# Twelve expert tiles chosen from counts in front of batch 11, the late tile table in pieces, and two row columns moved to ScalarE

### Which function is being tuned?

```python
x = x + attn(layernorm(x), Wq, bq, Wk, bk, Wv, bv, Wo, bo)    # T = 256, C = 128, rotary Q and K
h = layernorm(x)                                              # 4096 tokens of 128
w, ind = top_k(h @ Wr, 2); w = softmax(w)                     # 8 experts
for e in range(8):                                            # hidden size 512
    out += combine[:, e, None] * (gelu(h @ W1[e] + b1[e]) @ W2[e] + b2[e])
x = x + out
```

### Which lines change?

Twelve tiles are now chosen from the counts in front of batch 11. They are full tiles: the counts are divided by 256 and rounded down, so that no padding is needed. A table of their own is made on VectorE at the end of step 15, and SyncE loads the first six once the scatters of batches 0 to 10 have landed. TensorE, ScalarE and GpSimd wait for the early table alone, and the unrolled head of the expert stage grows from 6 to 12 tiles (four turns of the loop in place of five). The table of the other 27 tiles is made in pieces, one behind each of the head's tiles on VectorE. The 24 unread matmuls go.

The weights' split moves: in the attention loop ScalarE makes two high parts per turn and VectorE one low part, and the other low parts stand in steps 16 and 17 (four in each). Two columns of the rows, the result's number and the first expert, are written by ScalarE. The reciprocal of the softmax sum moves from the front of VectorE's step to the step before, in front of the rotary addition.

```diff
-EXPERT_UNROLL, EXPERT_HEAD = 6, 6
+EXPERT_UNROLL, EXPERT_HEAD = 6, 12
+EARLY, EARLY_BATCHES = 12, 11
...
-        WEIGHT_STEPS = {2: range(0, 1), 3: range(1, 2), 4: range(2, 3), B: range(3, 6), B + 1: range(6, 8)}
+        HIGH_STEPS = {2: (0,), 3: (1,), 4: (2,), B - 1: (13,), B: (14, 15)}
+        LOW_STEPS = {2: (0,), 3: (1,), 4: (2,), B: (8, 9, 10, 11), B + 1: (12, 13, 14, 15)}
+        LOOP_WEIGHTS = 3
...
+            sp.wait_ge(early, EARLY_STEPS)
+            for par in range(2):
+                sp.wait_ge(scat[par], 16 * NT * TOPK * len(range(par, EARLY_BATCHES, 2)))
+            for c, r in enumerate(load_registers(sp, early_rows[:, 0, 0:EU], SLOT_ROWS - TR)):
                 load_tile(0, c, r)
+            sp.wait_ge(tab, 1)
+            for e, r in enumerate(load_registers(sp, tail_i[:], (E - 1) * REGION + TOK)):
+                sp.dma_start(slots[bass.ds(r, TR), :]...)
+            for c, r in enumerate(load_registers(sp, early_rows[:, 1, 0:EU], SLOT_ROWS - TR)):
+                load_tile(0, EU + c, r)
+            sp.wait_ge(tab, TAB_STEPS)
...
+                if isinstance(i, int) and c == EARLY_BATCHES + 1:
+                    pe.wait_ge(early, 1)          # in transpose_xn2
...
+                if not isinstance(i, int):        # positions
+                    mm = nc.tensor.matmul(ps_early, ones_b, seen[:, par, 0, :], start=True, stop=True)
...
-            pe.wait_ge(scat_written, 1)
-            for _ in range(WARM):
-                mm = nc.tensor.matmul(bank[0][:, 0:TR], whl[:, 0, 0:P], whl[:, 0, 0:TR], start=True, stop=True)
-            mm.then_inc(warm_mm, 1)
-
-            pe.wait_ge(tab, TAB_STEPS)
+            pe.wait_ge(early, EARLY_STEPS)
...
-            parts = [(row_sum_inverse, -2), (residual, -2), ...,
-                     (rows_result, -3), (denominator, -3), (rows_first_expert, -3), ...]
+            parts = [(residual, -2), ..., (denominator, -3), ..., (row_sum_inverse, -1),
+                     (add_rope, 0), (seen_before_next, -3)]
...
+                    if c == B - 1:
+                        early_table_ends()
+                        early_table_tiles()
+                        early_table_rows()
+                elif c % 2 == 1:
+                    weights_low(i + LOOP_WEIGHTS)
...
-            dve.wait_ge(scat_written, 1)
-            for n in range(E, 2 * E):
-                weights_low(n)
...
                 if has(i, c, TILES):
                     results(i, c)
                     split_hidden(i, c)
+                if isinstance(i, int):
+                    table_part(c)
+                    due_part(c)
...
+                nc.scalar.copy(rows[:, par, :, RES], cf_sb[:, bass.ds(CF_RES + NT * q, NT)]).then_inc(row_res, 1)
...
+                nc.scalar.copy(rows[:, par, :, FIRST], topi[:, par, :, 0]).then_inc(row_first, 1)
...
-            for n in range(sum(map(len, WEIGHT_STEPS.values())), 2 * E):
-                weights_high(n)
```

More of the change, by code:

```diff
@@ L58 @@
 NORM_PIECES = ((0, 1), (1, 2), (2, 4), (4, 8), (8, 12), (12, B))
-EXPERT_UNROLL, EXPERT_HEAD = 6, 6
+EXPERT_UNROLL, EXPERT_HEAD = 6, 12
+EARLY, EARLY_BATCHES = 12, 11
+assert EARLY <= (EARLY_BATCHES * SEQ * TOPK - E * (TR - 1)) // TR and EARLY == EXPERT_HEAD
 EXPERT_TURNS = (TILES - 1 - EXPERT_HEAD) // EXPERT_UNROLL
@@ L158, in block_kernel @@
         ends = sb("ends", [P, E], F32)
[L159 to L164, removed]
+        LATE = TABLE - EARLY
+        early_i = sb("early_i", [P, E], I32)
+        early_nt = sb("early_nt", [P, E], I32)
+        early_upto = sb("early_upto", [P, E, E], F32)
+        early_ends = sb("early_ends", [P, E], F32)
+        early_begins = sb("early_begins", [P, E], F32)
+        early_capped = sb("early_capped", [P, E], F32)
+        early_past = sb("early_past", [P, EARLY, E], F32)
+        early_pastn = sb("early_pastn", [P, EARLY, E], F32)
+        early_done = sb("early_done", [P, EARLY], F32)
+        early_first = sb("early_first", [P, EARLY], F32)
+        early_tile = sb("early_tile", [P, EARLY], F32)
+        early_rows = sb("early_rows", [1, 2, 8], I32)
+        minus_used = sb("minus_used", [P, E + 1], F32)
+        late_nt = sb("late_nt", [P, E], F32)
+        late_step = sb("late_step", [P, E], F32)
+        past = sb("past", [P, LATE, E], F32)
+        pastn = sb("pastn", [P, LATE, E], F32)
+        expf = sb("expf", [P, LATE], F32)
+        tile_first = sb("tile_first", [P, LATE], F32)
+        donef = sb("donef", [P, LATE], F32)
+        tile0 = sb("tile0", [P, LATE], F32)
         tile_expert = sb("tile_expert", [P, TABLE], F32)
-        tile_row = sb("tile_row", [1, TABLE], I32)
+        tile_row = sb("tile_row", [1, LATE], I32)
         ahead_rows = sb("ahead_rows", [1, GROUPS - 1], I32)
@@ L242, in block_kernel @@
         crow_ok = sem("crow_ok")
-        whi_ok = sem("whi_ok")
+        whi1_ok = sem("whi1_ok")
+        whi2_ok = sem("whi2_ok")
         wlo_ok = sem("wlo_ok")
@@ L297, in block_kernel @@
         scat = [sem("scat0"), sem("scat1")]
-        res0 = sem("res0")
-        scat_written = sem("scat_written")
+        row_first = sem("row_first")
         warm_mm = sem("warm_mm")
+        early = sem("early")
         cnt_mm = sem("cnt_mm")
@@ L362, in experts @@
         def experts(eng, part, i):
+            if part != "head":
+                eng.wait_ge(tab, TAB_STEPS)
             cells, first = {"head": (head_experts[:], 0),
@@ L640, in up @@
                     pe.wait_ge(wlo_ok, E)
+                    pe.wait_ge(rope_k_ok, B)
+                    pe.wait_ge(v_ok, B)
+                if isinstance(i, int) and c == 1:
+                    pe.wait_ge(exp_ok, B)
+                    pe.wait_ge(pT_ok, B)
                 pe.wait_ge(ld_xt[c % EU], 16 * (i + c // EU + 1))
@@ L656, in down @@
                     pe.wait_ge(b2_rows, 48)
+                    pe.wait_ge(x1_ok, B)
+                if isinstance(i, int) and c == 1:
+                    pe.wait_ge(x2T_ok, B)
+                    pe.wait_ge(topi_ok, B)
+                    pe.wait_ge(slotb_ok, B)
                 pe.wait_ge(hlo_ok, j + 1)
@@ L793, in rows_low @@
                                         ALU.subtract).then_inc(row_lo, 1)
[L795 to L799, removed]
             def weights_low(n):
[L803 to L806, removed]
+                if isinstance(n, int) and n >= E:
+                    dve.wait_ge(whi2_ok, n - E + 1)
+                else:
+                    dve.wait_ge(whi1_ok, n + 1)
+                at = bass.ds(n * H, H)
+                nc.vector.scalar_tensor_tensor(out=whl[:, 1, at], in0=wf[:, at], scalar=WS, in1=whl[:, 0, at],
+                                               op0=ALU.mult, op1=ALU.subtract).then_inc(wlo_ok, 1)
             def top_values(i, c):
@@ L953, in split_b2, with early_counts @@
                 nc.vector.tensor_tensor(b2_part[:, 2, :], b2_rest[:, 0, :], b2_part[:, 1, :], ALU.subtract).then_inc(b2_ok, 2)
[L955 to L964, removed]
+            def early_counts():
+                nc.vector.tensor_copy(early_i[:], ps_early).then_inc(early, 1)
@@ new lines, in early_table_ends @@
+            def early_table_ends():
+                dve.wait_ge(early, 1)
+                nc.vector.tensor_scalar(early_nt[:], early_i[:], TR.bit_length() - 1, None,
+                                        ALU.logical_shift_right).then_inc(early, 1)
+                dve.wait_ge(early, 2)
+                nc.vector.tensor_tensor(early_upto[:], early_nt[:].unsqueeze(1).to_broadcast([P, E, E]),
+                                        cf_sb[:, CF_TRI:CF_TRI + E * E].rearrange("p (a b) -> p a b", a=E),
+                                        ALU.mult).then_inc(early, 1)
+                dve.wait_ge(early, 3)
+                nc.vector.tensor_reduce(early_ends[:], early_upto[:], AX.X, ALU.add).then_inc(early, 1)
@@ new lines, in early_table_tiles @@
+            def early_table_tiles():
+                tiles = cf_sb[:, CF_TILE:CF_TILE + EARLY]
+                dve.wait_ge(early, 4)
+                nc.vector.tensor_tensor(early_begins[:], early_ends[:], early_nt[:], ALU.subtract).then_inc(early, 1)
+                nc.vector.tensor_tensor(early_past[:], tiles.unsqueeze(2).to_broadcast([P, EARLY, E]),
+                                        early_ends[:].unsqueeze(1).to_broadcast([P, EARLY, E]), ALU.is_ge).then_inc(early, 1)
+                nc.vector.tensor_scalar(early_capped[:], early_ends[:], float(EARLY), None, ALU.min).then_inc(early, 1)
+                dve.wait_ge(early, 6)
+                nc.vector.tensor_reduce(tile_expert[:, 0:EARLY], early_past[:], AX.X, ALU.add).then_inc(early, 1)
+                nc.vector.tensor_tensor(early_pastn[:], early_past[:], early_nt[:].unsqueeze(1).to_broadcast([P, EARLY, E]),
+                                        ALU.mult).then_inc(early, 1)
+                dve.wait_ge(early, 7)
+                nc.vector.scalar_tensor_tensor(out=minus_used[:, 0:E], in0=early_begins[:], scalar=float(EARLY),
```

(109 more changed lines are left out.)

135 lines of the change are left out of this document (38 added, 97 removed).

### Where does the old version spend its time?

The page is one execution under the profiler, slowest core; times in us unless marked ns, Lnnn a source line. Parts: engine busy times, 40 slices in busy tenths (PEclk is TensorE's granted clock), DMA queues, the critical chain, the costliest instruction groups (busy, mean ns, idle before and its releaser), DMA issues.

```text
span 276.1 us, 8375 instructions
## 1 busy us (share of the span) xinstructions
PE 221.1 (80%) x2153; PEld 190.4 (69%) x2154; DVE 231.7 (84%) x996; ACT 169.4 (61%) x489; POOL 174.6 (63%) x172
## 2 busy tenths in 40 slices
PE   7686886899989898753078999999999999999600
PEld 2465765777777777642046989899898998999500
DVE  3878999999999999987975878878788787888683
ACT  3223864677777676664706768778677686777630
POOL 6423155777777677787700578777777878777740
PEclk9959999999999999965569999999999999999975
DMA  7999701111111111111444475544544444419868
GB/s 203 317 352 298 217 22 40 42 41 40 40 49 40 49 40 40 49 42 53 115 122 73 68 109 93 109 98 106 107 105 89 92 92 95 95 51 323 284 184 247
DMA packets 50756, 31.95 MB, mean 116 GB/s; under 512 B 35401, under 2 KB 43986, under 8 KB 50610
## 3 DMA queue, kind: packets, MB, share of 16 engines
q1 hardware_dynamic: 41536, 20.03, 29.3%
q0 software_dynamic: 4544, 9.48, 11.5%
q10 hardware_dynamic: 4658, 2.23, 2.9%
HBM read 12.99 MB, written 14.70 MB: 100 GB/s over the span
## 4 chain that ended last, share of the span: by engine, by line
issue 27%; DVE 21%; POOL 19%; PE 17%; DMA 8%; SPq 4%; ACT 2%; POOLq 1%; DVEq 0%; ACTq 0%
POOL ybuf L1386 17%; PE bank L503 5%; DVE nmax L767 3%; DMA x_sb<-x 2%; DVE st L716 2%; PE bank L519 2%; DVE rope_a L752 2%; DVE rope_b L752 2%; PE bank L572 2%; DVE topi L823 2%; SPq L422 2%; DVE x_sb L782 1%; DMA wf<-ybuf 1%; PE bank L542 1%; DMA slots<-pads 1%
## 5 line engine op out<-in xcount | busy, mean ns | idle before, releaser
L1386 POOL DMA_INDIRECT ybuf<-ys,dest x78 | 87.2, 1117 | 40.8 <-issue 24.8
L1283 ACT ACTIVATE hid<-bank,b1c 128x256 f32<-128x256 f32 x156 | 61.1, 474 | 38.4 <-PE bank L649 36.4
L1353 POOL DMA_INDIRECT slots<-rows,slot x64 | 64.4, 1007 | 28.1 <-DVE slot L914 14.1
L667 PE MATMUL bank<-whl,hhl 128*128 x312 | 57.9, 220 | 0.0
L668 PE MATMUL bank<-whl,hhl 128*128 x312 | 57.7, 219 | 0.0
L666 PE MATMUL bank<-whl,hhl 128*128 x312 | 57.6, 220 | 0.0
L1104 DVE SCALAR_TENSOR_TENSOR hhl<-hid,hhl 128x1024 f16<-128x1024 f32 x39 | 47.8, 1225 | 1.3
L647 PE MATMUL bank<-xtT,whl 128*128 128x256 f16 x156 | 42.6, 273 | 4.4 <-DMA xtT<-slots 2.7
L1102 DVE TENSOR_SCALAR hhl<-hid 128x1024 f16<-128x1024 f32 x39 | 27.1, 695 | 19.0 <-ACT hid L1283 19.0
L649 PE MATMUL bank<-xtT,whl 128*128 128x256 f16 x156 | 42.5, 273 | 0.0
L648 PE MATMUL bank<-xtT,whl 128*128 128x256 f16 x156 | 42.5, 273 | 0.0
(11 more groups left out here) (152 smaller groups left out, 495.4 us busy)
## 6 DMA issues: line engine op xcount, KB each, us to landing
wf<-w SPq DMA_DIRECT2D x1, 2048.0 KB, 9.9
wf<-ybuf SPq DMA_DIRECT2D x4, 512.0 KB, 5.0
wf<-ybuf SPq DMA_DIRECT2D x8, 256.0 KB, 3.7
out<-x_sb ACTq DMA_DIRECT2D x8, 256.0 KB, 2.8
ybuf<-ys,dest POOLq DMA_INDIRECT x78, 2.5
pads<-padt SPq DMA_DIRECT2D x1, 1064.0 KB, 9.3
slots<-pads SPq DMA_DIRECT2D x8, 133.0 KB, 3.3
slots<-rows,slot POOLq DMA_INDIRECT x64
```

The source lines that it names most:

```text
L667: nc.tensor.matmul(ps, hh, lo, start=False, stop=False)
L1283: op = nc.scalar.activation(hid[:, c % 2, k, :], ps_h[c % 2][k], ACT.Gelu, bias=b1c[:, bass.ds(e, 1), k], scale=1.0 / (XS * WS))
L1353: nc.gpsimd.indirect_dma_start(slots, bass.IndirectOffsetOnAxis(slot[:, par, a, k:k + 1], 0), rows[:, par, a, :], None, **({"engine_sem": ...
L1386: nc.gpsimd.indirect_dma_start(ybuf, bass.IndirectOffsetOnAxis(dest[:, c % EU, a:a + 1], 0), ys[:, c % 3, a, :], None).then_inc(st_y[c % E ...
```

### What were the times without the change?

| | |
|---|---|
| time, median of 3 runs | 279.31 us (278.95 to 280.05) |
| the profiled execution: time, span | 277.91 us, 276.1 us |
| TensorE busy | 221.1 us (80%) |
| VectorE busy | 231.7 us (84%) |
| ScalarE busy | 169.4 us (61%) |
| GpSimd busy | 174.6 us (63%) |
| TensorE's busy tenths in 40 slices of 6.9 us | 7686886899989898753078999999999999999600 |
| granted TensorE clock in the same slices | 9959999999999999965569999999999999999975 |

### What was expected?

VectorE was taken to bound the attention stage, and no engine's useful work the stretch between stages. The terms -12.8 + 1.5 + 1.5 + 0.5 - 0.7 gave -10 us, so 269.2 us, 266 to 273 us in 8 of 10 cases.

### Did it help?

The kernel now needs 2.7% less time.

The changed kernel takes 271.66 us, the median of four runs (270.75 to 273.76), against 279.40 us before (278.95 to 280.05; 279.31 us was the median of the first three). The medians differ by 7.7 us. The ratio is 0.973 with a 95% interval of 0.967 to 0.979, so it is faster by 2.7%. Its profiled execution took 271.33 us with a span of 269.4 us, 6.7 us under the 276.1 us of before.

What follows compares the result with a forecast made beforehand.

Steps and rivals of the forecast that it cites:

- 12.8 us go: Between the stages: with the early table the first up projection follows the final counts at once, saving 12.8 us.
- The low clock: Start of the expert stage: the first tiles run at TensorE's low clock, losing an estimated 1.5 us.
- The attention stage, net 1.5 us slower: Attention stage on VectorE: 4.5 us saved, against added low parts, early table and a bubble; net 1.5 us slower.
- the columns and the reciprocal: Attention stage: VectorE loses two small operations and the reciprocal wait, about 0.3 us per batch, 4.5 us in all.
- the low part: Attention loop: VectorE gains five low parts of the weights' split at 0.61 us each, 3 us.
- the early table and the bubble: End of the attention stage: 1.5 us for the early table on VectorE and about 1 us for a bubble.
- The bubble: Step 15: TensorE's transpose waits for the copy of the early counts, about 1 us.
- The expert stage, near zero: Expert stage: 0.5 us lost to the late table's pieces, some 0.7 us regained by one loop turn fewer.
- the late table's pieces: Expert stage: pieces behind the first tiles roughly fill VectorE's spare time, costing 0.5 us.
- a loop turn less: Expert stage: one loop turn fewer gives back some 0.7 us.
- The strongest way to slower: Attention stage: ScalarE's added 0.9 us per batch lengthens every batch, costing 14 us, time near 283 us; slower: chance 0.04.

### Why the prediction came out as it did

The forecast was 269.2 us, 10 us less than before, within 266 to 273 us. The time is 271.66 us: the right way and in the range, with about three quarters of the gain. Several terms of the sum missed, and some of the misses cancelled, as told below.

The main cause of the measured outcome is the early choice of the first twelve tiles. Before, 12.80 us passed from the final counts to the first up projection, in which the table was made, eight padding DMAs were issued and the first tile was loaded; after, it is 1.41 us. With the early table and all else kept, but the first load put back behind the padding and the complete table, the stretch is 13.44 us again and the kernel takes 284.93 us, 2.1% more than the kernel before. The moves of the weights' parts do not shorten it by themselves.

In the kernel before, the making of the table was not what ended last in that stretch:

```profile
136.72 0.15 DVE L1051 COPY tail_rows<-tile_row 1x8 int32<-1x8 int32 x1
...
142.09 1.30 SPq L437 DMA_TRANSPOSE xtT<-slots  x1
```

The first line completes the tables of experts and rows, the second is the first load, 5.2 us later; the last padding DMA was issued at 138.69 us and landed at 141.94 us. So a faster table alone would not have brought the first load forward. Full tiles from eleven batches need neither the padding nor the last rows, and that let the load go early. How much each of the two would have been worth by itself was not tested.

**"12.8 us go" was a step that failed in size.** The prediction let the first up projection follow the final counts at once. It saw what stood in front of it on other engines and not what TensorE itself had to do: load twelve registers with the tiles' experts. The trace has this only as 1.22 us of idle time with nothing to end it. With the register loads put in front of the counts' matmul the stretch from the counts to the first up projection was 0.32 us. So 11.4 us went, and 1.1 us of the rest were the registers.

**The low clock.** The prediction put 1.5 us to the first tiles at the low clock. It was 1.26 us: from the first up to the first down projection 6.69 us after and 5.43 us before. With unread matmuls in TensorE's waits ahead of it, it was 5.43 us again. Up to 135 us the granted clock is the lower of the two levels, 1.2 GHz, and from 140 us the higher:

```profile
125.00:132.50 7.50, 2.72 (x12) 2.06 (x12) 6.59 (x40) 2.07 (x10) 5.38 (x7) 0.50 0.66 105
132.50:135.00 2.50, 0.39 (x3) 0.24 (x3) 2.12 (x17) 1.76 (x5) 1.89 (x3) 0.50 0.16 55
135.00:140.00 5.00, 4.21 (x24) 2.99 (x24) 0.04 (x1) 1.65 (x5) 3.60 (x4) 0.66 0.62 161
140.00:145.00 5.00, 4.33 (x47) 3.63 (x48) 4.83 (x14) 3.58 (x10) 0.00 (x0) 1.00 0.58 154
```

These are windows of the changed kernel's trace: the stretch and its length, busy time of TensorE, its weight loads, VectorE, ScalarE and GpSimd, TensorE's granted clock, DMA share and GB/s. TensorE was busy 2.72 of 7.50 us at clock 0.50, then 4.21 of 5.00 us, and got the full clock. The Trainium skill, page TensorE: Matmul & The Clock Gate, part 1 (the HAM clock gate), says that the throttled state is the default and that activity releases it, at 2.4 GHz; the trace agrees.

**The attention stage, net 1.5 us slower, was a second mis-sized term.** Here and below a batch is timed by the instruction that computes the places (slots) of its rows. From batch 0 to the final counts it lost 3.31 us and not 1.5 us. The loop came out as reasoned, no turn gained or lost much (12.67 us before, 12.76 us after): what the columns and the reciprocal gave, the low part took. But the prediction counted 4.5 us for the columns and the reciprocal over all 16 batches; with them put back on VectorE the attention stage lost 3.25 us, 0.5 us per turn of two batches. And it counted 2.5 us for the early table and the bubble, where batches 11 to 13 took 15.49 us after and 12.40 us before, 3.1 us. The bubble was foreseen and is 1.54 us of it: with the copy of the counts placed ahead of the slot computation the final counts came that much sooner. The rest is put down to the early table's own instructions, which hold VectorE from 115.1 to 117.2 us; no run took them out.

**The expert stage, near zero, held.** The prediction had +0.5 us for the late table's pieces and -0.7 us for a loop turn less. From the first down projection to the split into two f16 parts of the last tile but one it was 103.80 us before and 104.12 us after. The two terms were not measured apart. The pieces cost nothing visible: with the table in one piece the stretch was 103.74 us, and four executions of variants with pieces had 103.69 to 104.07 us.

**The end was left out of the sum.** From the split of the last tile but one to the last scatter of results it was 10.67 us before and 11.67 us after, 1.00 us more, and 0.30 us more from there to the end of the span. In the chain of waits of the changed kernel one scatter's landing, which took 7.41 us beside the reading back of results, ends in this stretch:

```profile
242.74 7.41 DMA ybuf<-ys,dest
...
250.26 0.64 ACT ys L1395 x2
```

ScalarE may not overwrite its buffer before that scatter has landed. In the kernel before, no such wait is on the chain, which runs there from scatter to scatter on GpSimd. In the six variants of the changed kernel the chain has one such landing each, of 6.01 to 7.19 us, in four of them ending inside this stretch and in two before it or at its start; their stretches are 10.74 to 11.49 us. So all seven executions with the early choice lie above the single one of the kernel before, by 0.07 to 1.00 us. Whether the change has a part in this, and how much, was not tested and stays open.

**The start hid part of the miss.** The changed kernel's profiled execution reached batch 0's slot computation 1.50 us earlier than that of before. Of it 0.49 us is the landing of x (8.60 and 9.09 us); the rest was not followed up. It is luck of the execution: the variants, whose work up to there is that of the changed kernel or nearly, reached it at 32.4 to 35.7 us. Taken without the start, the other stretches of the two profiled executions account for 5.2 us and not 6.7 us.

**The strongest way to slower did not come.** ScalarE's 0.9 us more per batch would have cost up to 14 us had it lengthened each batch. The turn of the loop stayed near 12.7 us, with ScalarE busy 16.31 of 20 us (14.16 before) and VectorE 19.98 of 20 us (19.46 before): ScalarE's added work fell into its waits.

### What carries over to other kernels?

When a stage waits for a decision made from complete data, look for the part of the decision that is already safe on partial data: here full tiles of eleven batches of sixteen, enough to cover the rest of the decision. See first which of the waits in between ends last: here it was the landing of the padding, and not the table, which was ready 5 us before the first load. Then list what the engine itself still does between its last old and its first new instruction (register loads, the low clock after waits), for these stay when the waits on others have gone, and they cost 1.1 and 1.3 us here. A copy that one engine has to make before another may reuse a bank belongs directly in front of an instruction that the other already waits for; at the front of the next step it cost 1.5 us.

### What did the runs show of the hardware that was not expected?

The start of the kernel is not the same in each execution, by more than the landing of the inputs. The changed kernel and the variant that loads its first tile late have the same work there. Windows of their traces (columns as above), the changed kernel first:

```profile
16.00:18.00 2.00, 2.00 (x7) 1.46 (x6) 1.92 (x15) 0.00 (x0) 0.45 (x1) 0.50 1.05 390
18.00:20.00 2.00, 2.00 (x11) 1.68 (x10) 1.21 (x3) 0.93 (x5) 1.19 (x1) 0.76 1.06 331
20.00:22.00 2.00, 2.00 (x18) 1.85 (x17) 2.00 (x9) 1.47 (x4) 0.00 (x0) 1.00 1.07 293
...
28.00:30.00 2.00, 2.00 (x19) 1.87 (x18) 1.99 (x7) 1.73 (x7) 0.00 (x0) 1.00 1.13 333
```

```profile
16.00:18.00 2.00, 2.00 (x7) 1.57 (x8) 1.97 (x16) 0.00 (x0) 0.00 (x0) 0.50 1.03 373
18.00:20.00 2.00, 2.00 (x6) 1.55 (x6) 1.07 (x5) 0.91 (x4) 1.64 (x1) 0.50 1.05 368
20.00:22.00 2.00, 2.00 (x9) 1.56 (x7) 1.17 (x4) 0.00 (x0) 0.00 (x0) 0.50 1.04 296
...
28.00:30.00 2.00, 1.29 (x8) 1.17 (x8) 2.00 (x7) 1.92 (x8) 0.00 (x0) 0.73 1.05 336
```

In the second the clock stays at the lower level until 22 us and falls again at 28 us; batch 0's slot computation stands at 35.74 us against 32.52 us. The executions with a second fall near 28 us (that one, that with unread matmuls in TensorE's waits, and that with the registers loaded sooner) are the three that reach this instruction at 35.0 us or later; the five without it reach it at 32.4 to 34.0 us. That the fall is the cause of the later start, and not only comes with it, was not tested. The same page of the Trainium skill, in the same part, says that the gate's timing does not begin with the kernel and that the number of matmuls at the low clock varies from run to run; these windows agree. A gain of 1 us late in such a kernel can therefore be read in its stretch and not in four runs of the whole.
